# Tile 4's shift early in Pool's step, and a new order on VectorE and ScalarE in step 0

## The diff under test

In its queue Pool shifts tile 4 right after the residual of loop step 3, before the statistics and scatters. In step 0 VectorE makes the remainders of hidden parts 0 and 1 before the statistics of step 1's input; the argmax of the routing moves from between hidden parts 1 and 2 to between the two query remainders, the mean of the value bias to between the key remainders, and the counts behind them. TensorE makes the routing's counts after queries and keys. The normalisation of step 1's input moves from VectorE (four operations after the query remainders) to ScalarE (four activations between its roundings).

```diff
--- before.py
+++ after.py
@@ -583,9 +583,9 @@
             route_scores()
             front_transposes(0, True)
             front_h(0, range(6), True)
-            route_counts()
             front_qk(0, 0, True)
             front_qk(0, 1, True)
+            route_counts()
             front_v(0, True)
             front_ktok(0)
             te.wait_ge(rv, MATCHED + 1)
@@ -815,9 +815,13 @@
             act.dma_start(sorted_rows.rearrange("(n p) d -> p n d", p=P),
                           blank[:, :].unsqueeze(1).broadcast_to([P, SLOTS, ROW])).then_inc(blank_in, 16)
             q_rounded(0, 0)
+            lead_norm(1, (0,))
             q_rounded(0, 1)
+            lead_norm(1, (1,))
             k_rounded(0)
+            lead_norm(1, (2,))
             v_rounded(0, 0)
+            lead_norm(1, (3,))
             v_rounded(0, 1)
             ktok_rounded(0)
 
@@ -916,12 +920,10 @@
                     last = nc.vector.bn_aggr(mv1[:, c, :], st1[:, c, :])
                 last.then_inc(aggr1, 1)
 
-            def lead_norm(s):
-                dve.wait_ge(rstd1, s + 1)
-                if s:
-                    dve.wait_ge(fill, FILLS * (s - 1) + 2)
+            def lead_norm():
+                dve.wait_ge(rstd1, 1)
                 for c in range(CH):
-                    last = nc.vector.tensor_scalar(xn[:, c, :], xt[s % 2][:, c, :], mv1[:, c, 0:1], rs1[:, c:c + 1],
+                    last = nc.vector.tensor_scalar(xn[:, c, :], xt[0][:, c, :], mv1[:, c, 0:1], rs1[:, c:c + 1],
                                                    ALU.subtract, ALU.mult)
                 last.then_inc(xn_done, 1)
 
@@ -936,8 +938,8 @@
                 nc.vector.tensor_tensor(hT[:, m, 1, :], ring[(2 + m) % 3][:, :], hT[:, m, 0, :].bitcast(F32),
                                         ALU.subtract).then_inc(h_lo_dve, 1)
 
-            def q_rest(s):
-                for j in range(2):
+            def q_rest(s, js=(0, 1)):
+                for j in js:
                     dve.wait_ge(q_hi, 2 * s + 1 + j)
                     nc.vector.scalar_tensor_tensor(out=qT[:, 1, j, :], in0=ring[(8 + j) % 3][:, :],
                                                    scalar=b2c[:, Q, j:j + 1], in1=qT[:, 0, j, :].bitcast(F32),
@@ -1152,7 +1154,7 @@
             lead_stat(0)
             lead_var(0)
             route_signs()
-            lead_norm(0)
+            lead_norm()
 
             def weights_rest(ws):
                 for i in ws:
@@ -1179,28 +1181,28 @@
                                     w_mean[:, :].unsqueeze(2).broadcast_to([P, KC, C]), ALU.add).then_inc(w_even, 1)
             dve.wait_ge(small_in, 32)
             nc.vector.tensor_scalar(b2c[:, Q, :], b2c[:, Q, :], INV_SCALE, None, ALU.mult).then_inc(w_scaled, 1)
+            h_rest(0, 0)
+            h_rest(0, 1)
             lead_stat(1)
             lead_var(1)
-            h_rest(0, 0)
-            h_rest(0, 1)
-            route_argmax()
             h_rest(0, 2)
             h_rest(0, 3)
             weights_rest((5,))
             h_rest(0, 4)
             h_rest(0, 5)
-            route_ranks()
+            dve.wait_ge(w_scaled, 2)
+            q_rest(0, (0,))
+            route_argmax()
+            q_rest(0, (1,))
+            k_rest(0, 0)
             nc.vector.tensor_reduce(b_mean[:, :], b2v_row[:, :], AX_X, ALU.add).then_inc(b_even, 1)
             dve.wait_ge(b_even, 1)
             nc.vector.tensor_scalar(b_mean[:, :], b_mean[:, :], -1.0 / C, None, ALU.mult).then_inc(b_even, 1)
             dve.wait_ge(b_even, 2)
             nc.vector.tensor_scalar(b2v_row[:, :], b2v_row[:, :], b_mean[:, 0:1], None, ALU.add).then_inc(b_even, 1)
+            k_rest(0, 1)
             dve.wait_ge(b_even, 3)
-            dve.wait_ge(w_scaled, 2)
-            q_rest(0)
-            lead_norm(1)
-            k_rest(0, 0)
-            k_rest(0, 1)
+            route_ranks()
             v_biased(0, 0)
             v_biased(0, 1)
             ktok_rest(0)
@@ -1455,14 +1457,14 @@
             tile_shifted(0)
             for s in range(LAST):
                 residual(s + 1)
+                if s == 3:
+                    tile_shifted(4)
                 if s + 2 < STEPS:
                     rstd_lead(s + 2)
                 if s:
                     rstd_x1(s - 1)
                 if s > 1:
                     rows_sorted(s - 1, (0, 1))
-                if s == 3:
-                    tile_shifted(4)
                 rstd_out(s)
                 if s == 1:
                     pool.wait_ge(blank_in, 16)
```

## The computation

```python
def block(x):
    x = x + attn(layernorm(x))
    return x + ffn(layernorm(x))

def attn(x):
    mlp = lambda x, W1, b1, W2, b2: gelu(x @ W1 + b1) @ W2 + b2
    q, k, v = mlp(x, *q_weights), mlp(x, *k_weights), mlp(x, *v_weights)
    scores = einsum('bid,bjd->bij', q, k) / sqrt(256 * 512)
    out = einsum('bij,bjd->bid', scores * tril(ones((T, T))), v)
    return layernorm(out) * ln_w + ln_b

def ffn(x):                                   # tile_sigs 8 x 32, W 8 x 256 x 256
    idx = argmax(einsum('sp,tp->st', pe, sign(tile_sigs)), -1)
    return take(einsum('bsd,tod->bsto', x, W) + b, idx)
```

## Baseline

| | |
|---|---|
| median of 3 runs | 326.85 us (326.19 to 328.41) |
| the profiled execution | 326.22 us, its span 324.4 us |
| PE busy | 280.4 us (86%) |
| DVE busy | 228.2 us (70%) |
| ACT busy | 200.3 us (62%) |
| POOL busy | 166.3 us (51%) |
| chain that ended last | PE 69%, DVE 14%, POOL 7%, issue 4%, DMA 2% |
| mean granted TensorE clock | 0.946 |

### Its profile

The page is one execution under the profiler, slowest core; times in us unless marked ns, Lnnn a source line. Parts: engine busy times, 40 slices in busy tenths (PEclk is TensorE's granted clock), DMA queues, the critical chain, the costliest instruction groups (busy, mean ns, idle before and its releaser), DMA issues.

```text
span 324.4 us, 5575 instructions
## 1 busy us (share of the span) xinstructions
PE 280.4 (86%) x1828; PEld 252.3 (78%) x1828; DVE 228.2 (70%) x532; ACT 200.3 (62%) x402; POOL 166.3 (51%) x233
## 2 busy tenths in 40 slices
PE   5979999999999999949999999999999969995000
PEld 5758988997898889838978898899888969995000
DVE  3798678699779868953796689569669798885000
ACT  2476567857666875754668757785775469991000
POOL 3620622270684558084435480746444567777771
PEclk9599999999999999997999999999999999999555
DMA  8807971002011110110030100000014725943210
GB/s 213 286 3 233 341 203 32 2 27 70 0 69 67 32 66 2 66 65 18 16 100 32 68 0 2 33 34 3 33 34 129 244 91 174 282 145 108 74 56 0
DMA packets 24656, 28.01 MB, mean 86 GB/s; under 512 B 4722, under 2 KB 22386, under 8 KB 24564
## 3 DMA queue, kind: packets, MB, share of 16 engines
q1 hardware_dynamic: 15764, 13.07, 13.9%
q0 software_dynamic: 3488, 8.99, 7.9%
q10 hardware_dynamic: 5376, 5.59, 5.4%
HBM read 13.99 MB, written 14.56 MB: 88 GB/s over the span
## 4 chain that ended last, share of the span: by engine, by line
PE 69%; DVE 14%; POOL 7%; issue 4%; DMA 2%; ACT 1%; POOLq 0%; DVEq 0%; ACTq 0%
PE ring L424 37%; PE o_ps L424 10%; PE s_ps L424 6%; PE sc_ps L424 6%; POOL out_dram L1481 5%; PE w_ps L424 2%; PE ring L437 2%; DMA hT<-position_table 2%; PE ring L518 2%; DVE xres L1012 2%; PE ring L669 2%; DVE st L908 1%; DVE st L1019 1%; DVE xnT L931 1%; PE w_ps L561 1%
## 5 line engine op out<-in xcount | busy, mean ns | idle before, releaser
L424 PE MATMUL ring<-xnT,w_sp 128*128 128x512 f32 x288 | 74.7, 404 | 4.7 <-DVE hT L936 2.6
L424 PEld LDWEIGHTS ring<-xnT,w_sp 128*128 128x128 f32 x288 | 52.9, 192 | 18.0 <-DVE hT L936 3.9
L727 ACT ACTIVATE ring<-ring,b_cols 128x512 f32<-128x512 f32 x48 | 31.7, 660 | 27.2 <-PE ring L424 25.9
L424 PE MATMUL ring<-hT,w_sp 128*128 128x512 f32 x192 | 46.4, 397 | 0.0
L936 DVE TENSOR_TENSOR hT<-ring,hT 128x512 fp32r<-128x512 f32 x48 | 32.5, 685 | 13.5 <-ACT hT L730 13.4
L424 PEld LDWEIGHTS ring<-hT,w_sp 128*128 128x128 f32 x192 | 35.6, 190 | 8.2 <-DVE hT L936 0.2
L1414 POOL DMA_INDIRECT sorted_rows<-xres,slot_i x32 | 33.1, 1034 | 9.0 <-issue 6.4
L1380 POOL TENSOR_TENSOR vtok<-v,vtok 128x512 fp32r<-128x512 f32 x14 | 17.6, 1280 | 34.7 <-ACT vtok L749 34.7
L1361 POOL TENSOR_SCALAR nm<-mv 128x4 f32<-128x4 f32 x8 | 1.8, 230 | 58.3 <-DVE mv L916 58.3
L730 ACT CAST hT<-ring 128x512 fp32r<-128x512 f32 x48 | 28.2, 587 | 1.5
L424 PE MATMUL o_ps<-state,qT 128*128 128x256 f32 x174 | 27.1, 293 | 0.0
(11 more groups left out here) (184 smaller groups left out, 603.0 us busy)
## 6 DMA issues: line engine op xcount, KB each, us to landing
sorted_rows<-blank ACTq DMA_DIRECT2D x1, 5070.0 KB, 19.5
xt<-x SPq DMA_DIRECT2D x8, 512.0 KB, 3.6
slot_rows<-sorted_rows SPq DMA_DIRECT2D x23, 130.0 KB, 4.0
h<-sorted_rows SPq DMA_DIRECT2D x16, 130.0 KB, 3.2
w_stage<-tile_w SPq DMA_DIRECT2D x8, 256.0 KB, 2.8
hT<-position_table POOLq DMA_DIRECT2D x1, 512.0 KB, 6.5
sorted_rows<-xres,slot_i POOLq DMA_INDIRECT x32, 2.7
row_stage<-rows ACTq DMA_DIRECT2D x1, 384.0 KB, 8.2
```

The lines of the kernel that those rows point to most:

```text
L424: last = te.matmul(o, lhs[k][a], rhs[k][c], start=start and k == 0 and i == 0, stop=stop and k == n - 1 and i == 2, skip_group_check=check)
L727: nc.scalar.activation(full, ring[(2 + m) % 3][:, :], ACT.Gelu, bias=b1c[:, m // 2, m % 2:m % 2 + 1]).then_inc(gelu, 1)
```

## Forecast, written ahead of the run

TensorE was taken to bound the kernel, with 69% of the span. From 326.85 us, 6.0 for step 3 and 1.4 for step 0 were subtracted, giving 319.45; predicted 319.5 us, range 317.6 to 321.8.

## Timing with the edit

New time over old: 0.9767, so faster.

The changed kernel takes 319.18 us (median of 9 runs, 318.64 to 321.69), the kernel before 326.90 us in the same comparison. The ratio is 0.9767, with a 95% interval of 0.9744 to 0.9791: 7.7 us, or 2.3%, less. The profiled executions took 319.03 and 326.22 us; their spans are 317.2 and 324.4 us, 7.2 us apart.

The account below looks back on a forecast made before the run.

Parts of the forecast that it names:

- The wait for tile 4 goes: Loop step 3: TensorE's 4.48 us wait for tile 4 goes, as the shift, about 2.1 us, falls into Pool's idle time.
- The slow products behind the wait return too: Step 3, behind the wait: six matmuls took 1.63 us against 0.96; with transposes and three more matmuls about 1.5 us returns.
- Step 0: the statistics stand ahead of a remainder that TensorE needs: Hidden part 0: TensorE waits 1.85 us behind statistics of step 1's input (1.40 us, and aggregation); most of it goes.
- parts 3 to 5 and the queries start 2 us earlier: Step 0: in the new order hidden parts 3 to 5 and the queries start about 2 us earlier.
- Some of it is given back where ScalarE's four normalisations delay the keys' transposes: Step 0: four normalisations, 0.6 us each, delay the rounding; TensorE waits about 0.6 us before step 1's transposes.
- Step 0 as a gain of its own: Step 0: the reordering and the move to ScalarE give a net gain of 1.4 us.
- Later steps depend on these alone, so nothing is given back: Later steps: nothing given back, save a few tenths where VectorE or ScalarE become the last to arrive.
- The rival, a shift that holds back the work behind it in Pool's queue: Early shift waits for its tile, step 0 stalls on routing: about 329 us; slower by over 1% given 0.01.

## Afterwards

### Why the prediction was right

The main cause: TensorE stood idle for 4.48 us in step 3, waiting for tile 4, which Pool shifted late in its queue though it had been idle for 7.56 us before. The wait also brought TensorE's clock down to half, and the products behind it ran slowly for 3.3 us. With the shift in Pool's idle time the step takes 29.35 us instead of 35.42, 6.07 of the 7.2 us between the spans of the two traces. With Pool's shift moved alone the kernel took 320.09 us, against 326.72 before.

The prediction took 4.5 us for that wait, 1.5 for slow products behind it and 1.4 for step 0, 7.4 in all; the median fell by 7.7 us, from 326.90 to 319.18.

- *The wait for tile 4 goes, 4.5 us.* Right. The shift was put at 2.1 us and took 2.27, and Pool's next work, behind VectorE's statistics, was not delayed: 5.30 us of Pool's idle time are left.
- *The slow products behind the wait return too, 1.5 us.* Right, and it was the term easiest to miss. It was read from one group of six products that took 1.63 us behind the wait and 0.96 a little earlier. The granted clock there was 0.50 for 3.3 us of products, worth 1.6 us. Shown in two ways: with the wait filled by useless transposes the kernel took 324.87 us, 1.85 less than before, at a clock of 1.00; with the shift between statistics and scatters the wait was 1.71 us, the clock stayed at 1.00, and the step became 4.24 us shorter where the wait had shrunk by 2.77. That the size fits to a tenth is in part luck, since it was read from one execution: with step 0 changed alone the same wait of 4.48 us was followed by 4.7 us of products at half clock, worth 2.3 us.
- *Step 0: the statistics stand ahead of a remainder that TensorE needs, and most of a wait of 1.85 us goes; parts 3 to 5 and the queries start 2 us earlier.* The wait is right: 0.31 us remain of 2.10 over all hidden parts, and the other wait, 0.25 us behind the six small operations of the routing, is gone with their move. The 2 us are not all gain. The queries start at 23.74 us instead of 25.85, but 0.5 us of this is TensorE's routing counts, which had stood ahead of the queries and now stand ahead of the values; the values start only 1.63 us earlier. The sum had no term for this.
- *Some of it is given back where ScalarE's four normalisations delay the keys' transposes, 0.6 us of waiting.* Right in place, too large in size: the wait is 0.17 us, and TensorE's lead over before falls there by 0.33 us, from 1.59 to 1.26. So the net gain, 1.26 us for 1.4 predicted, came out close because two errors nearly cancelled: the counts left out, and too much given back. That is luck. The clock's first rise, after it had fallen near 10 us, also came 1 us later in the profiled execution of after, at 17.1 us and not 16.1. With step 0 changed alone it came at 15.7 us, and the stretch from the first hidden product to the next step's transposes took 23.29 us and not 23.94. That rise lies anywhere from 15.7 to 19.8 us in the seven profiled executions, and from 16.1 to 19.8 in the four with the old step 0, so the change didn't cause it.
- *Step 0 as a gain of its own.* The times bear it out only weakly. With step 0 changed alone the kernel took 326.17 us against 326.94, a ratio with an interval of 0.9950 to 1.0007, which includes no change. The whole change against Pool's shift alone is 319.18 against 320.09 us, 0.9 less, but from two comparisons. The traces are firmer. From the first hidden product to the next step's transposes they show 24.71 to 24.98 us in four executions with the old step 0, and 23.29 and 23.94 in two with the new one. With the normalisation back on VectorE it is 24.90 us and the kernel took 320.19: the reordering without the move to ScalarE brings nothing that can be seen. The move without the reordering was not run.
- *Later steps depend on these alone, so nothing is given back.* Right: the same transposes come 7.26 us earlier than before behind step 3, and the span ends 7.2 us earlier.

The sum was 319.45 us and the median is 319.18. That they differ by only 0.3 us is closer than the method can promise, since single runs lay between 318.64 and 321.69 us. The rival, a shift that holds back the work behind it in Pool's queue, did not come about. The tile's load had been issued at 106.23 us, and the shift began as soon as the residual was done, at 128.74 us, without a wait.

### What to carry to other kernels

Before a long wait of the engine that bounds the kernel, follow the releaser back: if the engine that releases it has idle time earlier in its own queue, and the input is already there, moving the work into that idle time can cost nothing, as here, and the idle time that the profile shows says how much fits. Price a long wait of TensorE by the wait and by the slow products behind it; compare the same group of products before and after the wait, since the busy share doesn't show it. Take that price as a range, since slow products behind the same wait cost 1.6 us in one execution and 2.3 in another. Moving work off one engine's critical stretch is worth what the next engine in line doesn't take back, so walk through both queues. An instruction that is moved from ahead of a stretch to behind it makes the stretch start earlier without any gain: count the lead behind its new place.

### What the runs showed of the hardware

TensorE's granted clock was 1.00 before the 4.48 us of idle time in step 3 and fell to 0.50 towards its end (at 145.8 us) or within it (at 142.0 us, after 2.3 us of idle time, in the run with step 0 changed alone); it stayed there for 3.3 us of products in the one and 4.7 us in the other, so that step 3 took 35.42 and 36.06 us. After idle times of 1.71 us (in the run with the shift between statistics and scatters) and 1.85 us (in step 0 of the kernel before) it was still 1.00. This agrees with the Trainium skill, "TensorE: Matmul & The Clock Gate", section "What's actually happening", which has two levels, 1.2 and 2.4 GHz, set by how busy the array has been.

With 34 transposes of the identity (3.92 us) and 0.71 us of idle time in the place of that wait the clock stayed at 1.00, and the products after ran at full speed. The same page of the Trainium skill, in "Part 4: PE-mode transpose", says that transposes don't count as busy in the same way; here the measurement is that these, in float32, were enough to hold a clock that was already up. Whether they would raise one from 0.50 was not tried. Nor does every busy TensorE keep its clock: at the start of the kernel before it fell from 1.00 to 0.50 at 9.3 us, while TensorE was making the routing's 16 products of 8 columns, behind 24 transposes of the identity and 0.85 us of idle time.

The first microseconds differ between executions of the same code more than step 0's whole gain does: the clock's first rise lay between 15.7 and 19.8 us in the seven profiled executions, of the two kernels and the five variants, and the first transposes of the input began between 9.89 and 12.84 us. An effect of one microsecond there is better read from the order of waits than from the time of a few runs.
